# Softmax denominators added up on VectorE in fp32 instead of by a ones matmul per key tile, and fp4 dequantization moved to a later stage

## The diff under test

Every exponential tile is added on VectorE to an fp32 accumulator ACC, one part of it for each of the two key tiles of a group. After a block the two halves are added to SUM1. SUM1's upper 16 bits are read as bf16, the rest is SUM2, whose upper 16 bits are again read as bf16, and what is left is SUM3. Three ones matmuls add the parts up into a slot of p_big two groups later; ScalarE copies the slot to DEN, and VectorE divides. EB has three buffers, and the V products of successive blocks alternate between two banks. The fill steps are spread evenly over the groups. The fp4 units done during attention (71 of 132) are done in the scan stage.

```diff
-DQ_ATT = [(0, 0, 1, 0)] + [(1, 2, 2, 0)] * 14 + [(0, 0, 0, 0)]
+NEB = 3
+def _slots():
+    out = []
+    for h in range(NH):
+        for gi in range(ATT_NG):
+            out.append((h, gi))
+            for hh, qq in ((h, 0), (h, 1), (h, 2), (h - 1, 3)):
+                if hh >= 0 and gi == (BLOCK_END_OF[qq] + 2) % ATT_NG:
+                    out.append((hh, "s", qq))
+    out.append((NH - 1, "s", 3))
+    return out
...
-    out = {gi: 20 for gi in first_of_block}
-    left = total - 20 * len(first_of_block)
...
+    out = {gi: total * (gi + 1) // ATT_NG - total * gi // ATT_NG for gi in range(ATT_NG)}
...
         # TensorE
+                def s_sums(k):
+                    hh, _, qq = SLOTS[k]
+                    wait_half(k)
+                    t.wait_ge(kb.sem("spl"), hh * 4 + qq + 1)
+                    dst = p_big[:, (k % 2) * 1024:(k % 2) * 1024 + 512]
+                    t.matmul(dst, ONESB[:], top_half(SUM1), start=True, stop=False)
+                    t.matmul(dst, ONESB[:], top_half(SUM2), start=False, stop=False)
+                    kb.inc(t.matmul(dst, ONESB[:], SUM3[:], start=False, stop=True), "sgr", 1)
...
                     if first:
-                        kb.w(t, "oan", base_oan + qq)
+                        kb.w(t, "oan", h * 4 + qq - 1)
                     for kti, (kt, qs, dg) in enumerate(rec):
-                        t.matmul(p_m2[:, qs:512], ONESB[:],
-                                 EB[gi % 2][:, kti * 512 + qs:(kti + 1) * 512],
-                                 start=st, stop=last)
-                        i = t.matmul(p_m1[:, qs:512], VTF[h % 2][:, kt * 128:(kt + 1) * 128],
-                                     EB[gi % 2][:, kti * 512 + qs:(kti + 1) * 512],
+                        i = t.matmul(PV[qq % 2][:, qs:512], VTF[h % 2][:, kt * 128:(kt + 1) * 128],
+                                     EB[(h * ATT_NG + gi) % NEB][:, kti * 512 + qs:(kti + 1) * 512],
...
         # ScalarE
-                    kb.w(s, "oco", base_grp + gi - 1)
+                    kb.w(s, "oco", base_grp + gi - NEB + 1)
+                    kb.w(s, "acd", base_grp + gi - NEB + 1)
...
+                    if k + 1 < len(SLOTS) and len(SLOTS[k + 1]) == 3:
+                        copy_sums(k + 1)
...
         # VectorE
+            def add_group(h, gi):
+                v.wait_ge(kb.sem("exf"), ex_after((h, gi)))
+                if all(dg is None for _, _, dg in rec):
+                    if rel == 0:
+                        i = v.tensor_copy(ACC[:], E[:])
+                    else:
+                        i = v.tensor_tensor(ACC[:], ACC[:], E[:], AL.add)
+                    kb.inc(i, "acd", 1)
+                    return
...                  # diagonal groups: one operation for each key tile
+            def split_sums(h, qq):
+                kb.vop(v.tensor_tensor(SUM1[:], ACC[:, 0:512], ACC[:, 512:1024], AL.add))
+                kb.vwait(v)
+                kb.vop(v.tensor_tensor(SUM2[:], SUM1[:], top_half(SUM1), AL.subtract))
+                kb.vwait(v)
+                kb.inc(v.tensor_tensor(SUM3[:], SUM2[:], top_half(SUM2), AL.subtract), "spl", 1)
...
+            def divide(h, qq):
+                kb.vop(v.reciprocal(DEN[qq % 2][:], DEN[qq % 2][:]))
+                kb.vwait(v)
+                kb.inc(v.scalar_tensor_tensor(OA[:, h * T + qq * 512:h * T + (qq + 1) * 512],
+                                              PV[qq % 2], 1.0, DEN[qq % 2][:], AL.mult, AL.mult), "oan", 1)
...
-                        dq.vec(v, DQ_ATT[h][qq])
+                        for hh, qq in ((h, 0), (h, 1), (h, 2), (h - 1, 3)):
+                            if hh >= 0 and gi == (BLOCK_END_OF[qq] + 3) % ATT_NG:
+                                divide(hh, qq)
...
         # next stage, TensorE
-            t.wait_ge(kb.sem("exf"), NH * ATT_TOTEXP)
+            t.wait_ge(kb.sem("exf"), ALL_EX)
...
         # scan stage, VectorE
             for nn in range(2, NCH):
                 gate(nn, 0)
                 gate(nn, 1)
-                dq.vec(v, 2)
+                dq.vec(v, 4)
                 scan(nn, 0)
                 scan(nn, 1)
-                dq.vec(v, 2 if nn in (2, 3, 4) else 1)
+                dq.vec(v, 5 if nn in (2, 3, 4, 5) else 4)
```

More of the change, by code:

```diff
@@ L315, with ex_after @@
     ATT_QLAST[_qq] = _gi
-ATT_TOTEXP = ATT_CUMEXP[-1]
-BLOCK_END = {gi + 1: qq for qq, gi in ATT_QLAST.items()}
-DQ_ATT = [(0, 0, 1, 0)] + [(1, 2, 2, 0)] * 14 + [(0, 0, 0, 0)]
+BLOCK_END = {gi: qq for gi, (qq, _) in enumerate(ATT_GROUPS)}
+BLOCK_FIRST = {qq: gi for gi, (qq, _) in reversed(list(enumerate(ATT_GROUPS)))}
+def _slots():
[8 more added lines that the diff above has]
+    return out
+BLOCK_END_OF = {qq: gi for gi, qq in BLOCK_END.items()}
+SLOTS = _slots()
+SLOT_OF = {e: k for k, e in enumerate(SLOTS)}
+SLOT_EX = np.cumsum([ATT_NEXP[e[1]] if len(e) == 2 else 1 for e in SLOTS]).tolist()
+ALL_EX = SLOT_EX[-1]
+def ex_after(e):
+    return SLOT_EX[SLOT_OF[e]]
 EARLY = [(hh, k, b) for b in range(4)
@@ L330, in _fill @@
     total = 12 * 16 + 4
-    first_of_block = [gi for gi in range(ATT_NG) if gi == 0 or ATT_GROUPS[gi - 1][0] != ATT_GROUPS[gi][0]]
-    rest = [gi for gi in range(ATT_NG) if gi not in first_of_block]
-    out = {gi: 20 for gi in first_of_block}
-    left = total - 20 * len(first_of_block)
-    for k, gi in enumerate(rest):
-        out[gi] = left * (k + 1) // len(rest) - left * k // len(rest)
+    out = {gi: total * (gi + 1) // ATT_NG - total * gi // ATT_NG for gi in range(ATT_NG)}
     steps = []
@@ L447, in build_program @@
     WQH = [sb(f"WQH{i}", [128, NCH * 384], BF16) for i in range(2)]
-    dq = DQ(kb, ins, scr)
     blockg = nc.Block()
@@ L592, in _ @@
                 sync.wait_ge(kb.sem("wq_0"), 32)
-        dq.pump_sync(sync, 2, lag=99)
     @block.vector
@@ L628, in build_program, with top_half @@
         OA = sb("OA", [128, NH * T], BF16)
-        EB = [sb(f"EB{i}", [128, 1024], BF16) for i in range(2)]
-        RD = sb("RD", [128, 512], F32)
+        EB = [sb(f"EB{i}", [128, 1024], BF16) for i in range(NEB)]
+        ACC = sb("ACC", [128, 1024], F32)
+        SUM1 = sb("SUM1", [128, 512], F32)
+        SUM2 = sb("SUM2", [128, 512], F32)
+        SUM3 = sb("SUM3", [128, 512], BF16)
+        DEN = [sb(f"DEN{i}", [128, 512], F32) for i in range(2)]
+        PV = [p_m1, p_m2]
+        def top_half(tile):
+            return tile[:].bitcast(BF16).rearrange("p (n k) -> p n k", k=2)[:, :, 1]
         free("QT0", "KT0", "VTF0", "VX0", "VX1", "WQH0", "WQH1")
@@ L754, in _, with wait_half @@
                 t.wait_ge(kb.sem("qe"), (28, 32)[h] if h < 2 else 16 * h + 8)
-                base_exp = h * ATT_TOTEXP
-                base_grp = h * ATT_NG
-                base_oan = h * 4
+                def wait_half(k):
+                    if k >= 2:
+                        t.wait_ge(kb.sem("exf"), SLOT_EX[k - 2])
                 def s_group(gi):
                     qq, rec = ATT_GROUPS[gi]
[L761 to L765, removed]
+                    k = SLOT_OF[(h, gi)]
+                    wait_half(k)
+                    half = (k % 2) * 1024
                     for kti, (kt, qs, dg) in enumerate(rec):
@@ L774, in s_group, with sums_behind @@
                     kb.inc(i, "sgr", 1)
+                def s_sums(k):
+                    hh, _, qq = SLOTS[k]
+                    wait_half(k)
+                    t.wait_ge(kb.sem("spl"), hh * 4 + qq + 1)
[3 more added lines that the diff above has]
+                    kb.inc(t.matmul(dst, ONESB[:], SUM3[:], start=False, stop=True), "sgr", 1)
+                def sums_behind(gi):
+                    k = SLOT_OF[(h, gi)] + 1
+                    if k < len(SLOTS) and len(SLOTS[k]) == 3:
+                        s_sums(k)
                 def do_group(gi):
                     qq, rec = ATT_GROUPS[gi]
-                    t.wait_ge(kb.sem("exf"), base_exp + ATT_CUMEXP[gi])
+                    t.wait_ge(kb.sem("exf"), ex_after((h, gi)))
                     if gi == 0:
                         t.wait_ge(kb.sem("qe"), 28 if h == 0 else 16 * (h + 1))
-                    first = (gi == 0 or ATT_GROUPS[gi - 1][0] != qq)
+                    first = BLOCK_FIRST[qq] == gi
                     if first:
-                        kb.w(t, "oan", base_oan + qq)
+                        kb.w(t, "oan", h * 4 + qq - 1)
                     for kti, (kt, qs, dg) in enumerate(rec):
-                        st = first and kti == 0
-                        last = (ATT_QLAST[qq] == gi) and (kti == len(rec) - 1)
-                        t.matmul(p_m2[:, qs:512], ONESB[:],
-                                 EB[gi % 2][:, kti * 512 + qs:(kti + 1) * 512],
-                                 start=st, stop=last)
-                        i = t.matmul(p_m1[:, qs:512], VTF[h % 2][:, kt * 128:(kt + 1) * 128],
-                                     EB[gi % 2][:, kti * 512 + qs:(kti + 1) * 512],
-                                     start=st, stop=last)
```

(99 more changed lines are left out.)

## The program it belongs to

```python
# layer 0: layernorm, then causal attention (16 heads of 128) + a linear layer with a 2-of-8 LoRA router
att = einsum('bhqd,bhkd->bhqk', q, k) / sqrt(128)
att = where(causal, -1e9, att)
att = softmax(att, axis=-1)                 # <- the sums that are changed
out = einsum('bhqk,bhkd->bhqd', att, v)
x = x + out_projection(out) + ffn0(xn)
# layer 1: layernorm, then a gated linear scan over tokens + an MLP with fp4 weights
w_gu, w_down = dequant_fp4(gate_up_packed, scales), dequant_fp4(down_packed, scales)
x = x + scan_attention(xn) + rms(down(silu(gate) * up))
```

## Baseline

| | |
|---|---|
| time, median of 3 runs | 4867.62 us (4865.33 to 5200.03) |
| profiled execution, its own time | 4865.07 us |
| its span on the slowest core | 4863.5 us |
| all cores | 4850.4 to 4863.5 us, granted clock 0.993 to 0.995 |
| TensorE (PE) busy | 4733.3 us, 97% |
| VectorE (DVE) busy | 1764.4 us, 36% |
| ScalarE (ACT) busy | 924.6 us, 19% |
| chain that ended last | PE 95%, DMA 2%, DVE 1%, ACT 1% |

### Its profile

The page is one execution under the profiler, slowest core; times in us unless marked ns, Lnnn a source line. Parts: engine busy times, 40 slices in busy tenths (PEclk is TensorE's granted clock), DMA queues, the critical chain, the costliest instruction groups (busy, mean ns, idle before and its releaser), DMA issues.

```text
span 4863.5 us, 59670 instructions; the slowest of 8 cores (4850.4 to 4863.5 us)
## 1 busy us (share of the span) xinstructions
PE 4733.3 (97%) x22652; PEld 2181.1 (45%) x22652; DVE 1764.4 (36%) x3201; ACT 924.6 (19%) x1247; POOL 125.5 (3%) x223
## 2 busy tenths in 40 slices
PE   5999999999999999999999999999999999999996
PEld 3444444444444444444444444444444444444442
DVE  5455555564554544333333474100111011111102
ACT  3444444443000111111111000000100110011001
POOL 0000000000000000000000000000000000000000
PEclk9999999999999999999999999999999999999998
DMA  6333333323887843333333485443454456445653
GB/s 170 71 83 87 83 85 82 89 68 69 207 197 176 189 88 86 81 78 71 72 68 79 114 196 158 156 162 131 170 192 161 160 171 193 153 159 180 193 178 118
DMA packets 297272, 634.82 MB, mean 131 GB/s; under 512 B 23600, under 2 KB 202864, under 8 KB 264352
## 3 DMA queue, kind: packets, MB, share of 16 engines
q1 hardware_dynamic: 215184, 447.81, 28.2%
q0 software_dynamic: 58480, 115.56, 15.1%
q10 hardware_dynamic: 23328, 67.64, 4.7%
HBM read 626.76 MB, written 119.54 MB: 153 GB/s over the span
## 4 chain that ended last, share of the span: by engine, by line
PE 95%; DMA 2%; DVE 1%; ACT 1%; issue 0%; POOL 0%; SPq 0%; DVEq 0%; ACTq 0%; POOLq 0%
PE p_hi L523 13%; PE p_hi L1166 11%; PE p_big L1166 11%; PE p_hi L1431 6%; PE p_hi L1437 6%; PE p_big L1431 6%; PE p_big L1437 6%; PE p_big L1476 6%; PE p_hi L1476 5%; PE p_big L938 4%; PE p_big L949 4%; PE p_big L768 2%; PE p_hi L787 2%; PE p_hi L790 2%; PE p_hi L1300 2%; PE p_big L1300 2%
## 5 line engine op out<-in xcount | busy, mean ns | idle before, releaser
L523 PE MATMUL p_hi<-XN,WQH 128*128 128x512 bf16 x3072 | 713.1, 380 | 2.4 <-ACT XN L566 1.8
L523 PEld LDWEIGHTS p_hi<-XN,WQH 128*128 128x128 bf16 x3072 | 298.1, 98 | 344.9 <-issue 5.2
L858 DVE RECIPROCAL RD<-p_hi 128x512 f32<-128x512 f32 x64 | 214.9, 3358 | 434.5 <-PE p_hi L790 434.5
L1431 PE MATMUL p_big<-XN,WG 128*128 128x512 bf16 x1408 | 320.5, 381 | 4.3 <-DMA WGU<-s_wgu 4.3
L1431 PE MATMUL p_hi<-XN,WG 128*128 128x512 bf16 x1408 | 318.2, 379 | 0.2 <-issue 0.2
L1437 PE MATMUL p_big<-XN,WGU 128*128 128x512 bf16 x1408 | 318.3, 379 | 0.0
L1437 PE MATMUL p_hi<-XN,WGU 128*128 128x512 bf16 x1408 | 318.2, 379 | 0.0
L1476 PE MATMUL p_big<-HQ,WD 128*128 128x512 bf16 x1408 | 305.4, 379 | 3.2 <-DVE HQ L1560 2.1
L825 ACT ACTIVATE EB<-p_big,CEXPB,CEXPS 128x1024 bf16<-128x1024 f32 x192 | 231.4, 1205 | 277.3 <-PE p_big L768 273.0
L1476 PE MATMUL p_hi<-HQ,WD 128*128 128x512 bf16 x1232 | 267.0, 379 | 2.1 <-DVE HQ L1560 2.1
L1560 DVE SCALAR_TENSOR_TENSOR HQ<-p_big,SG 128x512 bf16<-128x512 f32 x88 | 60.9, 692 | 519.7 <-PE p_big L1437 513.8
(11 more groups left out here) (199 smaller groups left out, 4862.2 us busy)
## 6 DMA issues: line engine op xcount, KB each, us to landing
WG<-s_wgu SPq DMA_DIRECT2D x88, 1024.0 KB, 7.0
WGU<-s_wgu SPq DMA_DIRECT2D x88, 1024.0 KB, 9.2
WD<-s_wdn SPq DMA_DIRECT2D x62, 1408.0 KB, 6.2
s_wgu<-dq_out SPq DMA_DIRECT2D x352, 128.0 KB, 2.0
WQH<-wqkv POOLq DMA_DIRECT2D x32, 768.0 KB, 12.3
s_wdn<-dq_out SPq DMA_DIRECT2D x88, 256.0 KB, 2.2
WPA<-baseT POOLq DMA_DIRECT2D x32, 512.0 KB, 7.1
WPB<-woT POOLq DMA_DIRECT2D x32, 512.0 KB, 10.9
```

The costliest lines, as they stand in the source:

```text
L523: i = t.matmul(item_f32(m), WQH[hh % 2][:, c * 384 + pi * 128:c * 384 + pi * 128 + 128], XN0[:, c * T + b * 512:c * T + (b + 1) * 512], st ...
L858: kb.vop(v.reciprocal(RD[:], p_m2))
L1431: i = t.matmul(gate_bank(tq, og), WG6[li % 2][:, c * 256 + j * 128:c * 256 + (j + 1) * 128], XN1R[:, c * T + tb:c * T + tb + 512], start=( ...
```

## Forecast, written ahead of the run

The prediction took TensorE to bound the kernel, busy 811 of 816 us in attention. Its terms gave 4867 - 77 + 11 + 13 + 8 = 4822, and with some old waits gone 4818 us, range 4785 to 4855.

## Measured

The edit cost 2.1% of the run time.

The changed kernel takes 4962.16, 4956.85 and 4984.33 us, against 4867.62 and 4865.33 us before: a ratio of 1.0208, 95% interval 1.0137 to 1.0279. It is slower; whether by more than 2% the interval leaves open. The forecast was 4818 us. In some executions of every kernel the cores of one die were held at a lower clock and ended later (here 5118 us after, 5200 and 5409 us before); all ratios leave these out, and every trace is read on a core that was not held. The profiled execution took 4962.16 us, its span is 4960.6 us.

A forecast was written before the change was run, and what follows sets the result against it.

The forecast's parts named there:

- 77 us of matmuls fewer: Attention, 16 heads: 119 us of matmuls lost and 42 us of new ones added, so TensorE's stream shrinks by 77 us.
- VectorE's 46 us of work per head: Attention: adds, splits, four reciprocals and four products take VectorE about 46 us per head, fitting inner heads with three EB buffers.
- The cost of a matmul in a stream: Attention: a 512-column matmul costs 0.219 us back to back; the ones matmul's 0.38 us is a latency that overlaps its neighbour.
- An inner head: Attention: an inner head lasts 64 us before the change, then about 60 us.
- The first head: Attention, head 0: little filler, about 36 us of matmuls before, so VectorE sets it; some 11 us given back.
- the last: Attention, last head: router's operations, and the last sum passes VectorE, TensorE and ScalarE before the next stage; about 13 us.
- The scan: Scan stage: 71 moved fp4 units add 378 us to VectorE, busy about 0.75 of the stage; that fits.
- an fp4 unit: VectorE: eight operations of 0.38 us and eight of 0.29 us, 5.3 us per unit.
- The late evacuations of the output projection: Output projection: the last four fp4 units hold up the first evacuations, costing about 8 us of TensorE.
- its rival: Scan steps and most heads: VectorE late for evacuations, TensorE waits, 4980 us; slower by over 2% was given 0.11.

## Looking back

### Why the prediction was wrong

**The outcome and its cause.** The kernel became 97 us slower (4863.5 to 4960.6 us of span) because TensorE stops in attention for results of VectorE, about twice in every head, and after the first of these stops mostly runs at half clock for some microseconds. Attention went from 1033.7 to 1118.9 us; 12.8 us more are in the output projection. The sum over TensorE in attention: 77 us of matmuls fewer by columns, 114 us more idle (18 to 132 us), and 49 us more busy time than the remaining matmuls should take; -77 + 114 + 49 is about the +85 measured. Of the idle time, 46 us are the wait of the first V product of a block for its bank, and 38 us the wait of the ones matmul for the split sums. Of the 49 us, 31 are gone in the kernel with the two edits named below, which has the same matmuls and a clock of 1.00 in the inner heads (all but the first and the last).

**The step that failed.** The prediction compared loads: VectorE's 46 us of work per head against a head of 60 us, "so VectorE fits there", and it put the waits of TensorE in the inner heads at nothing. The load was right: 713 us in 16 heads, 45 us each. But what counts is when the results arrive that TensorE waits for. The change put a reciprocal of 3.35 us behind the add of a later group, just ahead of the scaling that frees a bank: the last block of one head has to be scaled before the second block of the next head can start, and only the two groups of the first block lie between. It also spread evenly the filler (matmuls for the next head), of which 20 steps had stood as a lump in front of just this product. In most heads TensorE waited 3.1 us there, and 2.1 us more where the split of the second block stands behind the division of the first. With the old spread of filler put back and nothing else, the kernel took 1.0038 of the time before; with the division put ahead of the add, 1.0027; with both, 0.9967, a small gain (interval 0.9955 to 0.9980). With both, attention took 1003.5 us, and the two waits together 6 us instead of 85. Each time VectorE did the same work, so its load is not the cause. Without the reciprocals, which takes 214 us of work off VectorE, one run took 4838.8 us.

**What was not in the prediction at all.** After a stop of 3.1 us the granted clock fell to 0.50, that is 1.2 instead of 2.4 GHz, and ten fill matmuls took 4.47 us instead of 2.32. This came after twelve of the fourteen first stops in the inner heads, which lasted 3.1 to 3.5 us. After stops of 0.9 to 2.2 us in the inner heads it stayed at 1.00, in the changed kernel and in the three with the filler put back, the division moved, or both. TensorE was busy for 888 us in the fourteen inner heads, and for 857 us in the same heads with both edits; the 32 us between them are about half of the 67 us that the change saves there in matmuls. That the clock of TensorE is halved when the array has been idle is also what the Trainium skill states (TensorE: Matmul & The Clock Gate, Part 1: The HAM clock gate). The trace agrees, with 0.50 after twelve of these fourteen stops.

**The terms, one by one.** The cost of a matmul in a stream, 0.219 us and not the 0.38 us of its latency, is borne out: ten took 2.32 us at full clock.

An inner head took 65.9 us before (from the first scores matmul of one head to that of the next, mean of fourteen), 69.9 us after, and 62.0 us with both edits. The forecast said 64 us before, a misreading (the stretch of 816 us held 4260 matmuls of 344 per head, so 12.4 heads and not 12.7), and a fall of 4.8 us; with the waits gone the fall was 3.8 us.

The first head was to cost 11 us and the last 13 us, each less the 4.8 us of matmuls saved, so 14 us together. They rose by 29 us, and by 23 us with both edits. The first went from 42.4 to 52.4 us (48.0 with both edits), but VectorE, which was to set it by its load, was busy in it for only 36 us: it is waits again. The last went from 69.3 to 88.0 us (86.8), so this term was mis-sized by some 10 us: its idle time rose from 9 to 27 us, mostly in the router's chain of small operations. The likely cause, which no run isolates, is that these stand behind VectorE's new work.

The scan came out as forecast: no gap on TensorE from 1750 to 2800 us, 1.8 us more for the stage. VectorE's share there was 0.69 and not 0.75, since an fp4 unit costs 4.4 us and not 5.3: with the fp4 units moved and nothing else, VectorE's busy time in attention fell by 316 us for 71 units. The 5.3 us added up operations that overlap. The late evacuations of the output projection were right in kind, 12.8 us instead of 8: the trace shows one wait of 10.2 us and a lower clock after it, and with the fp4 units moved alone it was 12.5 us.

**The other side.** The prediction named as its rival that VectorE would be late, by bursts of fp4 units and by the adds, in each scan step and in most heads, for 4980 us. TensorE did wait in most heads, for the reciprocal and the order of the work more than for the adds, and in no scan step. The rival deserved more than a chance of 0.11: it was argued away by the busy share, which cannot tell it.

### What to carry to other kernels

When work moves to an engine that has room, follow each result that another engine waits for through that engine's order, with the durations of what stands ahead of it; a busy share of 63% hid two stops per head. Lumps of independent matmuls may be covering a latency: before spreading them evenly, look which wait they stand in front of. Put a long operation as early as its input allows, not after an add that waits for a later input. Where TensorE stops for some microseconds, look at the clock that it is granted afterwards and price that too: here it cost 32 us beside 85 us of the two waits.

### What the runs showed of the hardware that was not expected

A stop of 3.1 to 3.5 us in a stream that is otherwise full was followed, twelve times in fourteen, by a granted clock of 0.50 for 3 to 7 us; over the fourteen heads TensorE was busy 32 us longer than in the kernel with both edits, 2.3 us per head. Stops of 2.2 us and less in these heads were not followed by it. In the first head of the kernel with both edits, where small stops stand close together, the clock was at 0.50 after a stop of 1.2 us too.

A ones matmul that reads every second bf16 of an fp32 tile took 388 and 386 ns, one that reads a contiguous tile 377 ns. A copy of 1024 bf16 to fp32 took 691 ns on VectorE, against 1223 ns for the fp32 add of the same width.
